# ScalarE's first tap of B and C moved ahead of two weight-splitting copies in the even steps

### What is the reference?

```python
xn = layernorm(x)
gate, xBC, dt = split(xn @ in_proj_w.T)         # 8192 | 8192 + 2*8*128 | 128
xBC = silu(causal_conv(xBC, conv_w, 4 taps) + conv_b)
x, B, C = split(xBC)                             # 128 heads of 64; 8 groups of B and C, 128 wide
...                                              # decays from cumulative sums of A*dt
y = (C B^T * decay) @ (dt * x) + D * x           # per head, over both halves of the sequence
y = groupwise_rmsnorm(y * silu(gate)) * norm_w
s = y @ out_proj_w.T
g = silu(down(silu(gate_ffn(xn)) * up(xn)))
out = x + s * g
```

### Which lines change?

In ScalarE's program, in the even steps from 4 to 14, `first_tap` of B and C stands ahead of the two `high` of the next step's x items, no longer behind them. Nothing else differs.

```diff
                     if s % 2 == 0:
                         silu_conv(block_of(b, 1))
+                        first_tap(BLOCKS * (a // 2))
                         for n in ahead[0:2]:
                             high(n)
-                        first_tap(BLOCKS * (a // 2))
                         first_tap(block_of(a, 0))
                         silu_conv(BLOCKS * (a // 2))
                         squares(c)
```

### What did one profiled run look like?

The page is one execution under the profiler, slowest core; times in us unless marked ns, Lnnn a source line. Parts: engine busy times, 40 slices in busy tenths (PEclk is TensorE's granted clock), DMA queues, the critical chain, the costliest instruction groups (busy, mean ns, idle before and its releaser), DMA issues.

```text
span 318.0 us, 7806 instructions; the slowest of 8 cores (310.5 to 318.0 us)
## 1 busy us (share of the span) xinstructions
PE 302.7 (95%) x2292; PEld 266.3 (84%) x2292; DVE 243.5 (77%) x545; ACT 248.6 (78%) x432; POOL 248.8 (78%) x138
## 2 busy tenths in 40 slices
PE   6899799999789999999999999999999999999895
PEld 5799598888768989898988989898989889897574
DVE  3697798978394788849894888879887888689842
ACT  2458967998699996999789996999699968993120
POOL 3474599695999719997799949996999959995900
PEclk9999999999979999999999999999999999999996
DMA  6979999999995699939994699959981997000000
GB/s 165 321 224 321 223 286 335 336 318 289 309 328 195 197 331 276 397 117 309 309 360 187 226 311 302 398 166 298 384 299 30 302 388 257 23 1 2 3 0 33
DMA packets 19624, 75.98 MB, mean 239 GB/s; under 512 B 2176, under 2 KB 3328, under 8 KB 18304
## 3 DMA queue, kind: packets, MB, share of 16 engines
q1 hardware_dynamic: 17712, 64.41, 62.7%
q0 software_dynamic: 1728, 11.01, 11.2%
q10 hardware_dynamic: 144, 0.07, 0.1%
HBM read 75.15 MB, written 0.33 MB: 237 GB/s over the span
## 4 chain that ended last, share of the span: by engine, by line
PE 78%; DMA 8%; DVE 6%; issue 4%; ACT 2%; SPq 1%; DVEq 0%; POOL 0%; ACTq 0%; POOLq 0%
PE p_x L1146 26%; PE p_g L1166 11%; PE p_o L1180 10%; DMA w_raw<-in_w_items 6%; PE p_y L1260 4%; PE p_y L1251 4%; PE p_bc L1278 4%; PE p_bc L1126 3%; PE p_bc L1129 3%; PE p_x L1200 2%; PE p_bc L1200 2%; PE p_t_prev L1217 2%; PE p_t L1224 2%; PE p_t L1217 2%; DMA x_tok<-in_x 1%
## 5 line engine op out<-in xcount | busy, mean ns | idle before, releaser
L423 POOL TENSOR_TENSOR w_lo<-w_raw,w_hi 128x1024 fp32r<-128x1024 f32 (+1 forms) x95 | 223.6, 2382 | 10.4 <-DVE decay L794 6.4
L535 ACT ACTIVATE w_hi<-w_raw 128x1024 fp32r<-128x1024 f32 (+1 forms) x95 | 95.9, 1046 | 8.2 <-DMA w_raw<-in_dt_w 4.2
L779 DVE SCALAR_TENSOR_TENSOR x_conv<-p_x,param_cols,x_conv 128x255 f32<-128x255 f32 (+2 forms) x192 | 77.6, 472 | 3.8 <-ACT x_conv L547 3.3
L1146 PE MATMUL p_x<-xn_hi,w_hi 128*128 128x256 f32 x256 | 74.8, 292 | 0.6 <-DVE x_conv L779 0.6
L1146 PE MATMUL p_x<-xn_hi,w_lo 128*128 128x256 f32 x256 | 72.3, 283 | 0.0
L1146 PE MATMUL p_x<-xn_lo,w_hi 128*128 128x256 f32 x256 | 72.3, 282 | 0.0
L1146 PEld LDWEIGHTS p_x<-xn_hi,w_hi 128*128 128x128 f32 x256 | 48.8, 191 | 1.6 <-issue 0.7
L1146 PEld LDWEIGHTS p_x<-xn_lo,w_hi 128*128 128x128 f32 x256 | 49.0, 191 | 0.1
L1146 PEld LDWEIGHTS p_x<-xn_hi,w_lo 128*128 128x128 f32 x256 | 48.9, 191 | 0.0
L547 ACT ACTIVATE x_conv<-p_x,param_cols 128x256 f32<-128x256 f32 x64 | 32.4, 556 | 15.2 <-PE p_x L1146 14.8
L578 ACT ACTIVATE decay<-decay,dt_by_token 128x128 f32<-128x128 f32 x104 | 31.7, 391 | 0.9 <-DMA decay<-cum_rows_dram 0.9
(11 more groups left out here) (209 smaller groups left out, 605.6 us busy)
## 6 DMA issues: line engine op xcount, KB each, us to landing
w_raw<-in_w_items SPq DMA_DIRECT2D x104, 512.0 KB, 13.0
decay<-cum_rows_dram SPq DMA_DIRECT2D x7, 1024.0 KB, 7.0
ffn_w<-in_gate_t POOLq DMA_DIRECT2D x4, 896.0 KB, 11.7
ffn_w<-in_up_t POOLq DMA_DIRECT2D x4, 896.0 KB, 10.8
ffn_w<-in_down_t POOLq DMA_DIRECT2D x3, 1024.0 KB, 10.9
ffn_scale<-in_gate_s SPq DMA_DIRECT2D x4, 224.0 KB, 20.0
x_tok<-in_x SPq DMA_DIRECT2D x2, 256.0 KB, 3.7
ffn_w<-in_down_t POOLq DMA_DIRECT2D x1, 512.0 KB, 10.8
```

The source lines that it names most:

```text
L423: pool.tensor_tensor(lo_ring[n % NRING][:, cs], raw(n)[:, cs], hi_of(n)[:, cs].bitcast(F32), ALU.subtract).then_inc(lo_pool, 1)
L535: act.activation(hi_of(n)[:, cs], raw(n)[:, cs], ACT.Copy).then_inc(hi_act, 1)
L779: dve.scalar_tensor_tensor(dst[:, s:], src[:, 0:n - s], cw[:, col, TAPS - 1 - s:TAPS - s], dst[:, s:], ALU.mult, ALU.add).then_inc(taps, 1)
L1146: last = pe.matmul(bank[:, t * T:(t + 1) * T], w[:, ks], a[:, k, :], start=k == 0 and m == 0, stop=k == KH - 1 and m == 2)
```

### How fast was the old version?

| | |
|---|---|
| time, median of 3 | 317.15 us (317.15 to 317.77) |
| the profiled execution, its own time | 319.55 us |
| its span (core 1, the slowest) | 318.0 us |
| spans of the odd cores 1, 3, 5, 7 | 318.0, 316.6, 317.7, 316.8 us |
| spans of the even cores 0, 2, 4, 6 | 311.3, 311.2, 311.9, 310.5 us |
| busy on core 1: PE, DVE, ACT, POOL | 95%, 77%, 78%, 78% |
| chain that ended last | PE 78%, DMA 8%, DVE 6%, issue 4%, ACT 2% |

### What happened to the run time?

New time over old: 0.9917, so faster.

The kernel got faster, by less than 1%: 314.66 us (median of 7) against 317.15 us, ratio 0.9917, 95% interval 0.989 to 0.9944. In microseconds of 317.15 that is a gain of 2.6 us, between 1.8 and 3.5 us. The profiled execution took 314.66 us; its slowest core is now core 4 with 313.1 us, and core 1, the slowest before with 318.0 us, has 312.1 us.

What follows compares the result with a forecast made beforehand. TensorE was taken to bound the kernel from step 5 on, a chain of waits step 4 of the odd cores. Removing 3.25 + 1.63 = 4.9 us, with 0.9 us back, nets 4.0 us: 313.2 us, range 311.7 to 315.4 us.

Steps and rivals of the forecast that it cites:

- a wait for a load stood ahead of the tap on which TensorE hung: Step 4, odd cores: B and C's first tap waits behind two copies of late x items; TensorE idles 3.25 us.
- The clock behind the idle time: Gate's projection after step 4's idle time: 4.38 us against 2.75 us in step 5, so 1.63 us more to be removed.
- Step 4 on the stalled core: Step 4, odd cores: 3.25 us of idle time and 1.63 us of slower projection removed, 4.9 us together.
- The 0.9 us that were to come back: Step 4: tap of x behind the copies, y's split ends at 90.2 us, x's transposes wanted near 89.3 us.
- The other even steps: Even steps after 4: tap already waits for the projection; 2.0 us of copies fill 1.94 us of idle time; nothing either way.
- the net of 4.0 us: Whole kernel: 4.9 us removed in step 4 less about 0.9 us of new waiting.
- the even cores held to be out of it: Even cores lie 5 us and more below the odd ones and don't set the time.

Runs made afterwards that it cites:

- the two orders with freed copies: Old and changed order, step 4's two copies reading normalised tokens without waiting for their load: 316.14 us (ratio 0.9912) and 315.23 us (0.9896), against the kernel before.

### Why was the prediction right about the direction, and too large in its size?

**Main cause: in step 4 a wait for a load stood ahead of the tap on which TensorE hung. Shown.** The forecast was that ScalarE's two copies wait for late weights in step 4, that the first tap of B and C is held up behind them, and that TensorE idles 3.25 us for y. With the tap ahead of the copies in step 4 alone the kernel took 315.37 us against 318.81 us, a gain of 3.5 us (2.4 to 4.6), as large as that of the whole change (2.6 us, 1.8 to 3.5) within the intervals; with it in steps 6 to 14 alone it took 318.62 us, no gain. With the order of before and the two copies of step 4 reading data that were there already, it took 316.14 us, 2.8 us less (1.5 to 4.1), and in its profile TensorE waited at most 0.4 us for y in that step on any core. So most of what the change took off the path was the wait for the load. The 2 us of copying ahead of the tap are the smaller part, an estimated 0.6 to 0.9 us of idle time on three of the four stalled cores and 1.6 us on core 1; as a time of the kernel that part is not shown, since the two orders with freed copies are only 0.5 us apart, within noise.

**The clock behind the idle time. Borne out on core 1, but not a fixed price.** The forecast put 1.63 us on top of the 3.25 us, because the gate's projection after the idle time took 4.38 us. Without the idle time it takes 2.75 us. Its mean granted clock was 0.61 with the idle time ahead of it and 1.00 without, so most of it ran at 1.2 GHz, the lower of the two levels, and now all of it runs at 2.4 GHz. In its slow part three 512-column matmuls took 91.40 - 90.12 = 1.28 us, 427 ns each from start to start; at full clock the twelve take 2.75 / 12 = 229 ns each. The Trainium skill, "TensorE: Matmul & The Clock Gate", Part 1, gives 426.7 ns for 512 columns, start to start, at the lower level and 215.7 ns at the upper. This trace agrees for the lower level; for the upper one the measured 229 ns holds here. Of the four stalled cores before, cores 1, 5 and 7 ran their projection at a mean granted clock of 0.61 to 0.63, but core 3, with 3.17 us of idle time, ran it at 1.00, so there this term was nothing. Why core 3 was spared stays open.

**Step 4 on the stalled core. Borne out.** 4.9 us were to go from it. From the last part of the projection of B and C (77.45 us before, 76.09 us after) to the start of the output projection of step 5 (113.03 and 106.97 us) core 1 took 35.58 us before and 30.88 us after: 4.7 us less. It reached that projection 6.1 us earlier in all; the other 1.4 us is that it came to step 4 earlier, ahead of the first changed line, which is no work of the change.

**The 0.9 us that were to come back. Right in kind, and it depends on the load.** The tap of x stays behind the copies, so the split of y ends late and holds up the transposes of x. Where the items were late this is there: 0.48 us on core 4 of the changed kernel, 1.1 us on core 7 with the change in step 4 alone. On core 1 the items were in time and the transposes of x did not wait.

**The other even steps. Borne out.** The forecast had nothing gained or lost there, since the tap waited for the projection of B and C and not for the copies. From the tap of B and C in step 6 to the end, core 1 takes 198.9 us before and 199.0 us after.

**What failed: the net of 4.0 us taken off the median, and the even cores held to be out of it.** Measured were 2.6 us, at most 3.5 us by the interval. Three things are wrong with that term. First, the rows came from an execution of 319.55 us, 2.4 us above the median of 317.15 us. In both profiles the time is 1.55 us above the slowest core's span (319.55 - 318.0, 314.66 - 313.1), so the median before means a slowest core of about 315.6 us and, by this estimate, a smaller loss than the one in the rows. Second, the 1.63 us for the clock were taken as part of every stall, and one stalled core of four had none of it. Third, the time is the maximum over eight cores, and the forecast followed one. With the stall gone the slowest core is another: core 4 at 313.1 us, which stood 0.46 us behind core 1 at the transposes of y (84.46 against 84.00 us) and lost 0.48 us more at those of x. Cores without a stall lay at 310.5 to 311.9 us before and have nothing to gain by this change. The other timed executions after had slowest cores of 314.5, 313.9, 312.2, 312.2 and 312.2 us.

The forecast also said that the even cores do not set the time. That was so in the one execution it read. In seven of the 14 executions of the kernel before beside the experiments an even core was the slowest, at up to 318.7 us, and in one no core was above 312.7 us and the kernel took 314.21 us, about as much as the changed one. So what the change brings depends on how late the loads are, and on how many cores, in the executions that set the median; that is a reading of these spans, as those executions have no trace.

**What made the items late is only partly settled.** The load was saturated in those stretches (the DMA engines' share is 1.00 from 72 to 92 us on core 1), but it was so too on core 0, which had no stall (1.01), so saturation alone does not tell them apart. Which cores are late differs from execution to execution: cores 1, 3, 5 and 7 before, cores 1, 3, 5 and 6 with the change in steps 6 to 14 alone. Why a given core comes late was not tried.

### What carries over to other kernels?

In an engine's list that is worked off in order, each wait for a transfer holds up everything behind it, and so what others wait for goes ahead of the work that waits for a load, even where most steps show no difference: here one step out of six had the gain, and the other five showed none. The Trainium skill, "TensorE: Matmul & The Clock Gate", section "Architectural detail", calls ScalarE's queue a strict FIFO, first in, first out. The trace of the kernel before agrees: the tap's input was there (the last part of the projection of B and C had started at 77.45 us, and TensorE was on other work from 78.27 us), and yet the tap began only at 84.87 us, as the second late copy (from 83.91 us, 1.06 us long) came to its end. And before a stall is taken off the measured time, compare the profiled execution with the median and the slowest core with the next: the gain ends where the next core, or the typical execution, begins.

### What did the runs show of the hardware that was not expected?

Cores running the same program differ by up to 7.5 us (310.5 to 318.0 us before), and nearly all of it has arisen by step 6: the time from there to the end is 318.0 - 119.12 = 198.9 us on core 1 and 311.3 - 112.45 = 198.9 us on core 0. The late set is not tied to a core's share of the work: before, it was the four odd cores, and with the change in steps 6 to 14 alone core 6 was stalled in place of core 7. On core 1 an idle time of 3.25 us on TensorE cost 1.63 us more behind it, half of itself again, by a mean granted clock of 0.61; on core 3 of the same execution 3.17 us of idle time were followed by a granted clock of 1.00 and cost nothing more.
